# An eleventh place in the weight ring, the second layer's value weights later in the stream, and three short reorderings

### Which function is being tuned?

```python
x = x + xattn0(layernorm(x), ctx)          # 16 heads of 32
# first FFN: top 2 of 8 experts by sigmoid scores
h = silu(einsum('td,ehd->teh', xf, w1))    # w1 8 x 1024 x 512
expert_out = einsum('teh,edh->ted', h, w2) # w2 8 x 512 x 1024
x = x + einsum('te,ted->td', comb, expert_out)
x = x + xattn1(layernorm(x), ctx)          # with biases
# second FFN: top 1 of 8 experts
h = gelu((xhat * s_e + b_e) @ w1_e + b1_e) # w1 8 x 512 x 128
x = x + mask_e * (h @ w2_e + b2_e)
```

### Which lines change?

- The second half of `Kst` (heads 8 to 15), which nothing reads between the first layer's scores and the second layer's stacking, becomes one more ring place, for units up to entry 25 of the ring; it is free after the first layer's scores, and the second layer's stacking of those heads waits for its last unit's use.
- The second layer's value weights move from behind step 4's units to behind step 7's, and the three early value products from steps 8, 10, 12 to 10, 12, 14.
- Of the ten split pieces ahead of the first silu on ScalarE, and ahead of its gating on VectorE, seven move behind them.
- In the last FFN the mask is transposed one group of hidden products earlier and spread one group earlier, and the last piece of the last unit goes behind the third pair of hidden rows on VectorE.

```diff
--- before.py
+++ after.py
@@ -28,7 +28,7 @@
 UNIT = C * D
 STAGES = 4
 SLOTS, KEPT = 10, 7
-HIDDEN_SLOT = SLOTS
+HIDDEN_SLOT, KST_SLOT = SLOTS, SLOTS + 1
 N_PR, N_PT = 3, 5
 
 
@@ -55,7 +55,7 @@
 def weight_stream():
 
     first = [("w" + k + "0", None, 0) for k in "kqvo"]
-    later = {4: "wv1"}
+    later = {7: "wv1"}
     rest = []
     for p, (name, e) in enumerate(FFN_STEPS):
         rest += [(name + "_0", e, half) for half in range(2)]
@@ -89,7 +89,7 @@
 
     for k, n in enumerate(ATT_UNIT[0]):
         put(n, k)
-    early = [HIDDEN_SLOT, 4, 5, 6, 1, 2] + list(range(KEPT, SLOTS))
+    early = [HIDDEN_SLOT, 4, 5, 6, 1, 2, KST_SLOT] + list(range(KEPT, SLOTS))
     for m, k in enumerate(early):
         put(RING_UNIT[m], k)
     put(ATT_UNIT[1][0], 0)
@@ -108,12 +108,13 @@
             if slot[RING_UNIT[freed]] != HIDDEN_SLOT:
                 free.append(slot[RING_UNIT[freed]])
             freed += 1
-        k = next(k for k in free if k < KEPT or n in RING_UNIT)
+        k = next(k for k in free if k < KEPT or n in RING_UNIT and (k != KST_SLOT or n <= LAST_IN_KST))
         free.remove(k)
         put(n, k)
     return slot, before
 
 
+LAST_IN_KST = RING_UNIT[25]
 SLOT, BEFORE = place_units()
 
 
@@ -180,7 +181,7 @@
                 for p, (name, e) in enumerate(FFN_STEPS) if name == "w1"}
 REST_PIECES = {p: STEP_PIECES[p][PIECES * (p == EARLY_STEP) + len(GATED_PIECES.get(p, ())):] for p in range(NSTEPS - 1)}
 
-TAIL_AT = (2, 2, 1, 1, 1, 3, 10)
+TAIL_AT = (2, 2, 1, 1, 1, 3, 3, 7)
 
 ATT0_AT = (0, 0, 2, 2, 1, 1, 1, 1, 1, 1, 1, 1, 0, 0, 0, 0, 0, 0)
 assert sum(STEP_PIECES, []) == pieces_of(AFTER_TAIL, NS - 5)
@@ -260,6 +261,8 @@
                 return hidden_all[:, 0:UNIT].bitcast(fp16).rearrange("p (s n) -> p s n", s=2)
             if k < KEPT:
                 return W[:, k, :, :]
+            if k == KST_SLOT:
+                return Kst[:, NH // 2:NH, :].rearrange("p h n -> p (h n)")[:, 0:2 * UNIT].rearrange("p (s n) -> p s n", s=2)
             k -= KEPT
             return shared[:, k * UNIT:(k + 1) * UNIT].bitcast(fp16).rearrange("p (s n) -> p s n", s=2)
 
@@ -350,7 +353,7 @@
 
         RAW_AT = {7: (0,), 8: (1,), 9: (2, 3)}
 
-        V1_AT = {8: [0], 10: [1], 12: [2]}
+        V1_AT = {10: [0], 12: [1], 14: [2]}
 
         def values_at(layer, s):
 
@@ -427,6 +430,8 @@
             old = BEFORE[n]
             if KEPT <= SLOT[n] < SLOTS and old is None:
                 eng.wait_ge(pv[0], NH)
+            if SLOT[n] == KST_SLOT and old is None:
+                eng.wait_ge(scores[0], NH)
             if old is None:
                 return
             if old in RING_UNIT:
@@ -481,6 +486,8 @@
                     sp.wait_ge(k_lo[layer], 4 * pair + 4)
                     if layer == 1:
                         sp.wait_ge(scores[0], 8 * pair + 8)
+                    if layer == 1 and pair == 1:
+                        sp.wait_ge(ffn_used, max(RING_UNIT.index(n) for n in RING_UNIT if SLOT[n] == KST_SLOT) + 1)
                 at = 8 * pair + 2 * j
                 sp.dma_start(Kst[32 * r:32 * r + 32, at:at + 2, :].rearrange("p h n -> p (h n)"),
                              KT[32 * j:32 * j + 32, r % 2, 2 * pair:2 * pair + 2, :].rearrange("p g n -> p (g n)"))\
@@ -1023,12 +1030,12 @@
             bias_columns(28, 32)
             gate(1)
             hidden_last(0)
+            mask_transpose()
             hidden_last(1)
-            mask_transpose()
-            hidden_last(2)
             pe.wait_ge(mask_out, 1)
             mask_spread(0)
             mask_spread(1)
+            hidden_last(2)
             hidden_last(3)
             output_bias()
             for e in range(NE):
@@ -1247,6 +1254,7 @@
                     silu(e)
                 if p == 0:
                     gates_out()
+                    split(tail_pieces(7))
                 if name == "w1":
                     split(GATED_PIECES[p])
                     if e > 0:
@@ -1589,6 +1597,8 @@
                     split(STEP_PIECES[p][:PIECES])
                 if name == "w1":
                     hidden_gate(e)
+                    if p == 0:
+                        split(tail_pieces(7))
                     split(GATED_PIECES[p])
                     if e > 0:
                         hidden_low(e)
@@ -1621,11 +1631,13 @@
             inner_biases()
             dve.wait_ge(param_hi, 1)
             low(b2h[0:NE, 1, :], by_expert[0:NE, :], W_SCALE, b2h[0:NE, 0, :]).then_inc(param_lo, 1)
-            split(pieces_of(NS - 1, NS - 1)[1:])
+            split(pieces_of(NS - 1, NS - 1)[1:3])
             hidden_pre(0)
             for pair in range(1, NE // 2):
                 hidden_pre(pair)
                 hidden_last_low(pair - 1)
+                if pair == 2:
+                    split(pieces_of(NS - 1, NS - 1)[3:])
             hidden_last_low(NE // 2 - 1)
             dve.wait_ge(y1_ps, 1)
             dve.wait_ge(x_upd, X_ATT1)
```

### What does the profiler show before the change?

How to read it: one execution, slowest core, us unless ns; L and a number is a source line. 1 busy time by engine, 2 the same in 40 slices (tenths; PEclk the granted TensorE clock), 3 DMA queues, 4 the chain that set the end, 5 groups by cost and what they waited for, 6 DMA issues and landing times.

```text
span 254.6 us, 6908 instructions; the slowest of 8 cores (252.3 to 255.0 us)
## 1 busy us (share of the span) xinstructions
PE 227.6 (89%) x2874; PEld 177.6 (70%) x2874; DVE 198.5 (78%) x374; ACT 180.6 (71%) x368; POOL 68.0 (27%) x84
## 2 busy tenths in 40 slices
PE   6778999989898999799969899999989798879984
PEld 2346645577666579799969787979945476668961
DVE  3657836897896887999969999995754799988671
ACT  3479726979986467988869978894932699889150
POOL 1010597066730000000000000000049999920100
PEclk9999999999999999999989999999999999999999
DMA  6995449999999634799999999999993500000001
GB/s 141 290 321 197 117 111 285 164 244 417 369 310 249 137 147 165 261 332 304 321 332 345 336 328 328 324 328 330 233 319 74 169 3 3 0 4 0 3 0 32
DMA packets 10173, 53.28 MB, mean 209 GB/s; under 512 B 1640, under 2 KB 1768, under 8 KB 4638
## 3 DMA queue, kind: packets, MB, share of 16 engines
q1 hardware_dynamic: 10142, 52.84, 67.7%
HBM read 48.20 MB, written 0.20 MB: 190 GB/s over the span
## 4 chain that ended last, share of the span: by engine, by line
PE 60%; DVE 22%; ACT 7%; DMA 5%; issue 3%; SPq 2%; POOL 0%; POOLq 0%; ACTq 0%; DVEq 0%
PE psum L621 43%; DVE shared L1288 6%; DVE negmax L1375 6%; DMA stage<-in_wq 5%; PE psum L885 3%; PE psum L926 3%; DVE W L1288 2%; DVE KT L1288 2%; PE psum L832 2%; PE psum L753 2%; ACT W L1063 2%; PE psum L741 1%; ACT shared L1123 1%; ACT shared L1133 1%; PE psum L767 1%
## 5 line engine op out<-in xcount | busy, mean ns | idle before, releaser
L1063 ACT ACTIVATE W<-stage 128x512 f16<-128x512 f32 x108 | 60.2, 622 | 8.7 <-DMA stage<-in_w 4.4
L1288 DVE SCALAR_TENSOR_TENSOR W<-stage,W 128x512 f16<-128x512 f32 x96 | 60.0, 684 | 7.6 <-ACT W L1063 7.5
L587 POOL TENSOR_TENSOR rstd<-ve,mhalf 100x1 f32<-100x1 f32 x4 | 2.9, 730 | 137.0 <-DVE ve L1323 125.3
L621 PE MATMUL psum<-ctxH,W 128*128 128x361 f16 x192 | 34.3, 327 | 3.1 <-DVE ctxH L1545 3.1
L1375 DVE TENSOR_REDUCE negmax<-psum 100x1 f32<-100x722 f32 x32 | 28.8, 902 | 6.3 <-PE psum L741 6.2
L621 PE MATMUL psum<-xT,W 128*128 128x100 f16 x672 | 32.1, 207 | 1.1 <-DVE xT L1288 0.8
L621 PE MATMUL psum<-W,ctxH 128*128 128x512 f16 x144 | 32.9, 379 | 0.0
L621 PEld LDWEIGHTS psum<-xT,W 128*128 128x128 f16 x672 | 31.1, 97 | 2.0 <-DVE W L1288 1.2
L1123 ACT ACTIVATE shared<-psum,negmax 100x722 f32<-100x722 f32 x32 | 27.8, 869 | 5.2 <-DVE negmax L1375 5.2
L753 PE MATMUL psum<-small,shared 100*128 100x100 f32 x192 | 23.7, 259 | 8.2 <-DVE shared L1288 6.4
L753 PEld LDWEIGHTS psum<-small,shared 100*128 100x128 f32 x192 | 18.9, 141 | 15.7 <-issue 13.1
(11 more groups left out here) (143 smaller groups left out, 338.2 us busy)
## 6 DMA issues: line engine op xcount, KB each, us to landing
stage<-in_w SPq DMA_DIRECT2D x32, 1024.0 KB, 9.0
Kst<-KT SPq DMA_DIRECT2D x48, 90.2 KB, 7.5
W<-in_w SPq DMA_DIRECT2D x3, 1024.0 KB, 14.8
stage<-in_wq SPq DMA_DIRECT2D x2, 1024.0 KB, 11.3
stage<-in_wv SPq DMA_DIRECT2D x2, 1024.0 KB, 10.4
stage<-in_wo SPq DMA_DIRECT2D x2, 1024.0 KB, 12.7
shared<-in_ctx SPq DMA_DIRECT2D x4, 361.0 KB, 8.5
stage<-in_wk SPq DMA_DIRECT2D x4, 256.0 KB, 7.4
```

Source lines behind the costliest of these rows:

```text
L621: ins = mm(out, lhs[i][k == 2], rhs[i][k == 1], start=first and i == 0 and k == 0, stop=last and i == n - 1 and k == 2)
L1063: nc.scalar.activation(out[:, 0, :], src, copy, scale=W_SCALE)\
L1288: return v.scalar_tensor_tensor(out, src, scale, high, ALU.mult, ALU.subtract)
```

### How long did it take before?

| what | before |
|---|---|
| median of 3 runs (lowest, highest) | 259.51 us (258.27, 260.26) |
| the profiled execution's own time | 257.09 us |
| its span on the slowest core | 255.0 us |
| granted TensorE clock, share of full speed | 0.992 to 1.000 on all cores |
| TensorE, VectorE, ScalarE busy, of the span | 89%, 78%, 71% |
| DMA share, 90 to 100 us | 0.31 |
| DMA share, 110 to 120, 140 to 150, 170 to 180 us | 1.01, 1.01, 0.97 |
| VectorE busy, in the same three stretches of 10 us | 10.00, 9.61, 8.12 us |
| first FFN on TensorE | 92.8 to 184.3 us |

### Faster or slower?

Change in run time: +0.83%.

The changed kernel took 260.36 us (median of 17 runs, 259.29 to 271.03); beside it the kernel before took 258.44 us (17 runs). The ratio is 1.0083, with a 95% interval of 1.0059 to 1.0106: slower by 0.8%, about 2.1 us. (The highest runs, up to 282 us, fell into a disturbed state of the chip that any kernel shows now and then; the ratios leave them out.)

What follows compares the result with a forecast made beforehand. From 100 to 180 us the weight stream was taken as the bound, the last unit's arrival and split ending the first FFN. Gains of 2.3 + 0.6 = 2.9 us took 259.5 to 256.6 us; range 252.8 to 260.0.

Steps and rivals of the forecast that it cites:

- the end of the first FFN: First FFN's result copy on ScalarE goes at about 182 instead of 184.29 us, behind the output weights' earlier split: 2.3 us won.
- if TensorE is done by then: Condition on the first FFN's result copy going at about 182 us; it had waited 1.66 us for TensorE.
- counter-case: ScalarE splits one unit further before silus 2 to 5; silus up to 3 us later, TensorE waits, time ends at 261.
- within 1%: Outcome class for the whole kernel's time: chance 0.38, beside 0.5 for faster by over 1% and 0.12 for slower.
- can close: First FFN: units two places ahead of TensorE can close its gaps of 1.64, 1.86 and 1.29 us, bringing no byte sooner.
- The front: Start of the first FFN: first silu at about 100 instead of 103.72 us, winning 1.3 us at expert 0's raw product.
- the split of units 10 and 11: Early first FFN: this split slips by about as much as the 1.3 us won at expert 0's raw product.
- the early loads stay where they were: First FFN: early loads are paced by ScalarE's pieces, which were said to stay in place, so no byte comes sooner.
- The tail: Last FFN: mask one group of 24 matmuls (1.24 us) earlier, two VectorE splits out of the way; 0.6 us won.

### Why was the prediction wrong?

The prediction was 256.6 us, a gain of 2.9 from a base of 259.5 (three runs): 2.3 at the end of the first FFN and 0.6 in the last one. The kernel became 0.8% slower instead (260.36 us against 258.44, 17 runs each).

**The main cause, shown.** The eleventh place and the later value weights let the program's schedule put one more unit's split pieces ahead of several silus. ScalarE runs its list in order, and the weight loads keep the DMA engines full there (share 0.97 to 1.02 in each 4 us between 112 and 136 us). So each unit ahead of a silu is a load to wait for. The silu of expert 3, whose operand TensorE had finished at 126 us, went at 137.3 us instead of 133.1 (medians of the eight cores). The low part of its hidden rows, which VectorE writes behind the silu, came too late for TensorE, which then waited 3.2 us for it on the slowest core (5.9 us for all such waits, median of the cores). With the four pieces of that one unit put behind the silu and nothing else changed, the ratio to the kernel before fell from 1.0083 (1.0059 to 1.0106) to 1.0010 (0.9972 to 1.0048); with all the schedule set back, to 1.0009.

The Trainium skill, "PSUM — Partial Sum Buffer", section "Engine vs sequencer instructions", says that ScalarE's queue is strictly first in, first out; the trace agrees, with a silu that starts 11 us after its operand is complete and right behind the piece in front of it.

**The step that failed: "if TensorE is done by then".** The prediction let the last weight unit (the second layer's output weights) and its split set the end of the FFN, and took the 1.66 us for which ScalarE's copy of the FFN's result had waited for TensorE for something that would go away. TensorE set that end before and after: the copy waited 0.5 to 1.7 us for it before and 2.3 to 2.9 us after. (How much longer it waits is no measure of the loss: the third early value product, 2.8 us of TensorE, was moved and now stands just ahead of the last w2, when ScalarE has all but finished its list.) Even the split that the prediction wanted earlier follows TensorE. In the kernel before, the output weights' four pieces are the last of ten that ScalarE runs without a gap from 177.33 to 182.62 us, and this run starts behind the silu of expert 7, which had waited for its product:

```profile
174.66 0.84 ACT L1160 ACTIVATE hidden_all<-psum 128x800 f32<-128x800 f32 x1 [2.82 <-PE psum L621]
```

The forecast had these pieces end at 181.2 us instead; in the changed kernel they ended at 183.4.

Priced by the medians of the cores, from the start of expert 0's w2 product (in fp32) to the copy: the start came 1.6 us earlier, the waits for low parts added 5.9, and TensorE's stalls for which the profile names no releaser gave back 3.0 (3.85 to 0.85). That is 1.3 us, and the copy came 3.3 us later. The other 2 us are of the size of the clock's fall: at a granted clock of 0.93 to 0.96 over 46 us, an estimate from these means is 1.8 to 3.2 us less work of TensorE. Filling its waits with matmuls on zeros kept the clock full on seven of eight cores and brought the copy 1.7 us forward in the profiled execution; the time itself (ratio 1.0052, 1.0003 to 1.0101) leaves the clock's share open.

The Trainium skill, "TensorE: Matmul & The Clock Gate", section "Part 1: The HAM clock gate", describes a clock that is throttled by default and released by activity; the trace agrees in direction, with a granted clock of 0.53 behind a stretch in which TensorE was busy 2.10 us of 4.

**The counter-case that was named.** The prediction's counter-case, silus up to 3 us later and an end at 261 us, 1.5 us above its base, is the way it went, and it went further: the silu of expert 3 was 4.2 us late and the kernel about 2.1 us slower. At 0.8% the result lies in the class "within 1%", which had a chance of 0.38; the sum itself put these waits at nothing. The rows for them were at hand: on the slowest core TensorE reached w2 of expert 3 only 2 us after its low part was ready, so any delay of that silu well beyond 2 us had to show.

**The gaps that the deeper ring "can close".** Gaps of TensorE of 1.64, 1.86 and 1.29 us were put down as something that units further ahead would close. They name no releaser, and they come at fixed counts of TensorE's instructions, a multiple of 127 or 128 matmuls apart, whatever the order of the weights. They shrank only while other waits lay in their place: with the old schedule and the same eleven places these stalls were back at 5.15 us.

**What held.** The front was sized about rightly: 1.3 us forecast, 1.6 measured at the start of expert 0's w2 product, and the early first silu alone made the kernel before faster, 0.9947 (0.9909 to 0.9985). The prediction called this gain swallowed by the split of units 10 and 11, which slips; alone, the later pieces cost no time. Its premise that the early loads stay where they were did not hold: the DMA share from 100 to 108 us fell from 0.85 to 0.80 with the early silu alone and to 0.77 in the changed kernel. The later loads matter in the new order: with the ten pieces put back ahead of the first silu, and the ring and its schedule kept, the silu of expert 3 was at 134.8 us instead of 137.3; the ratio, 1.0053 (1.0023 to 1.0084), is too near the changed kernel's to say what that gave. The tail was right too: from the result copy to the end, 0.6 us less on the five cores with a full clock. The kernel with the early silu alone, which lacks the tail's edits, stays at 70.65 to 70.8 us there on seven cores, against 70.2. (Only one of VectorE's pieces moves there, not two as the prediction has it.)

**What stays open.** With the schedule set back, the early silu and the tail's 0.6 us should have shown as a gain, as the early silu alone does; the ratio was 1.0009 (0.9971 to 1.0048). The intervals of the two overlap a little, and the stalls without a releaser were larger (5.15 us against 3.85 before; 5.0 with the ten pieces put back ahead of the first silu). What the ring place and the late value weights cost beyond the schedule wasn't isolated.

### What carries over to other kernels?

More buffer places are a gain only where an engine waits for a place; where a list in program order is tied to them, count what each new place moves ahead of the work that the critical engine needs. On an engine that both unpacks a saturated stream and runs the activation of the main chain, one unit more ahead of the activation is one load more to wait for: 4.1 us here (the silu at 137.25 us with that unit's pieces ahead of it, at 133.13 with them behind), for a unit that takes ScalarE 2.2 us. Before pricing a gap as closable, see whether it names a releaser at all.

### What did the runs show of the hardware?

TensorE's waits without a releaser (`issue` in the lines) come at fixed counts of instructions. With the old schedule and all else of the change, TensorE's timeline reads:

```profile
116.25 3.30 PE L630 MATMUL psum<-hidden_all,shared 128*128 128x100 f16 x71
120.16 1.28 PE L630 MATMUL psum<-hidden_all,shared 128*128 128x100 f16 x25 [0.61 <-issue]
121.28 4.46 PE L630 MATMUL psum<-xT,W 128*128 128x100 f16 x96
125.58 0.43 PE L630 MATMUL psum<-hidden_all,W 128*128 128x100 f16 x6
127.92 4.16 PE L630 MATMUL psum<-hidden_all,W 128*128 128x100 f16 x90 [1.91 <-issue]
131.92 1.82 PE L630 MATMUL psum<-xT,W 128*128 128x100 f16 x37
135.06 2.80 PE L630 MATMUL psum<-xT,W 128*128 128x100 f16 x59 [1.32 <-issue]
```

From one stall to the next it is 25 + 96 + 6 = 127 matmuls, then 90 + 37 = 127. On all cores of the two kernels and the five variants that were run, between 104 and 190 us, each of the 118 distances is one to six times 127, or up to two more. In the kernel before and in the changed one a stall stands behind the same 37 matmuls of w1 of expert 4 (1.86 and 1.53 us). With 2 + 4 matmuls on zeros put in ahead of it, it came behind 31 instead of 37, six earlier:

```profile
133.43 1.55 PE L628 MATMUL psum<-xT,W 128*128 128x100 f16 x31
136.85 3.07 PE L628 MATMUL psum<-xT,W 128*128 128x100 f16 x65 [1.88 <-issue]
```

So they follow the place in TensorE's instruction stream, not the data. The trace also shows what ends them. It has a DMA queue for instructions, here from the page of the kernel before (packets, MB, share of the 16 engines):

```profile
q8 instruction: 22, 0.36, 0.6%
```

Its packets have 16 KB each; there are 22 or 23 on each core for 2874 matmuls, one per 125 to 131, and about 7 us lie between two of them while the stalls show. On the slowest core four of them land at 127.27, 134.89, 142.06 and 178.07 us, and the four stalls end at 128.61, 136.29, 143.44 and 179.58. Of the 172 such stalls on all cores of these seven kernels between 104 and 190 us, every one ends 0.8 to 1.6 us after such a packet has landed. By this match TensorE stood there for its next instructions. Whether the full DMA engines made these packets late wasn't tried.

A clock that has fallen costs beyond the wait ahead of the fall: with the granted clock at 0.53 and 0.61 the 96 matmuls of w2 of expert 3 took 7.0 us (141.26 to 148.24), where 96 such matmuls at full clock took 4.2 us (152.54 to 156.78).
